# One recurrence over all eight head groups, with norms partly divided out, in a decoder layer on one core

### Which function is being tuned?

```python
bc = jnp.einsum('bti,oi->bto', value, W_bc).reshape(Bsz, Tlen, H, 4, N)
bc = bc / (jnp.sqrt(jnp.sum(bc * bc, axis=-1, keepdims=True)) + EPS)
Bz, Bx, Cz, Cx = (bc[..., 0, :], bc[..., 1, :], bc[..., 2, :], bc[..., 3, :])
u = value.reshape(Bsz, Tlen, H, DH)
def step(carry, inp):
    z, s = carry
    u_t, dt_t, k_t, Bz_t, Bx_t, Cz_t, Cx_t = inp
    dtE = dt_t[:, :, None, None]
    S = 1.0 / (1.0 + dt_t[..., None] * k_t[..., None] + (dt_t * dt_t)[..., None] * A)
    z = S[..., None] * (z - dtE * A[None, :, :, None] * s + dtE * (Bz_t[..., None] * u_t[:, :, None, :]))
    s = s + dtE * z + dtE * (Bx_t[..., None] * u_t[:, :, None, :])
    y = jnp.einsum('bhn,bhnd->bhd', Cz_t, z) + jnp.einsum('bhn,bhnd->bhd', Cx_t, s)
    return ((z, s), y)
```

### Which lines change?

The recurrence runs once for all eight groups, with rows of 2x4x128 elements per step in place of 2x4x64 in two recurrences. All casts of step widths and coefficients come first. Of the second unit's projections (`bc`, in the order of `BC_ORDER`) all are emitted between the first unit's groups. Bx and Cz are no longer scaled: the input values are multiplied by the inverse norm of Bx (`own_inputs`, turned by `u_turn`) and the outputs by that of Cz, and Bz and Cx are scaled by the ratios of their norms to these. The spread of a ratio (`rn_cast`) is now two fp32 products of 256 columns and not three bf16 products of 512. The keys stay in step order: `kt` is 16 products with the unit matrix per key, where there were four transposes, and `attend` reads its weights with a stride. The first unit's chain is issued between the operations of the second unit's groups (`beside`), and its outputs between those groups on TensorE. The skip term is worked out on VectorE; the head's transposes of the values are gone.

```diff
+BC_ORDER = [0, 1, 2, 3, 6, 7, 4, 5]
...
+                    def half_cast(bank, weights, moving, half):
+
+                        if half:
+                            pe.wait_ge(halves, made(halves))
+                        ins = pe.matmul(bank[:, half * TH:half * TH + TH], weights, moving, start=True, stop=True)
+                        ins.then_inc(*((v_full, 1) if half else (halves, one(halves))))
+
+                    def rn_cast(g, c, half):
+
+                        k = v_at[("rn", g, c)]
+                        if not half:
+                            pe.wait_ge(rn_steps, RN_STEPS * (g // UG) + RATIO_STEPS)
                             pe.wait_ge(v_free, k - 1)
-                            rows = slice(32 * c, 32 * c + 32)
-                            for part in range(3):
-                                last = pe.matmul(P[2 + k % 2][:, :], rn_pick_sb[rows, g * 128:g * 128 + 128],
-                                                 rn_parts[rows, part, :], start=(part == 0), stop=(part == 2))
-                            last.then_inc(v_full, 1)
-
-                    def kt(g):
-                        pe.wait_ge(main_steps, MAIN_STEPS * g + KEY_STEPS)
-                        for j in range(2):
-                            o = a_bank(("kt", g, j))
-                            pe.wait_ge(a_free, a_at[("kt", g, j)] - 1)
-                            for t in range(TT):
-                                last = pe.transpose(
-                                    o[:, t * 128:t * 128 + 128],
-                                    kappa_sb[:, g % 2, j, t * 128:t * 128 + 128], eye_sb[:, :])
-                            last.then_inc(a_full, 1)
+                        row = 64 * (c == CX) + 32 * half
+                        half_cast(P[2 + k % 2], rn_pick_sb[row:row + 32, g * 128:g * 128 + 128],
+                                  rn[row:row + 32, g // UG, TH:2 * TH], half)
...
+                    def u_turn(u):
+                        k = a_at[("ut", u)]
+                        pe.wait_ge(v_free, v_at[("fb", u)] + 1)
+                        pe.wait_ge(a_free, k - 1)
+                        for t in range(TT):
+                            last = pe.transpose(P[k % 2][:, t * 128:t * 128 + 128], u_own[:, t * 128:t * 128 + 128],
+                                                eye_sb[:, :])
+                        last.then_inc(a_full, 1)
...
+                    def kt(g, j):
+
+                        if j == 0:
+                            pe.wait_ge(main_steps, MAIN_STEPS * g + KEY_STEPS)
+                        o = a_bank(("kt", g, j))
+                        pe.wait_ge(a_free, a_at[("kt", g, j)] - 1)
+                        kappa = by_step(kappa_sb[:, g % 2, j, :])
+                        for ch in range(NC):
+                            t, c = divmod(ch, CT)
+                            last = pe.matmul(o[32 * c:32 * c + 32, t * 128:t * 128 + 128], kappa[:, :, ch],
+                                             eye_sb[:, :], start=True, stop=True)
+                        last.then_inc(a_full, 1)
+
+                    def kt_and_cast(g):
+
+                        kt(g, 0)
+                        rn_cast(g + 1, BZ, 0)
+                        rn_cast(g + 1, CX, 0)
+                        kt(g, 1)
+                        rn_cast(g + 1, BZ, 1)
+                        rn_cast(g + 1, CX, 1)
...
-                                kappa = kappa_sb[:, g % 2, j, ch * L:ch * L + L]
+                                kappa = by_step(kappa_sb[:, g % 2, j, :])[:, :, ch]
...
+                    for i in range(8):
+                        bc(i)
+                        if i == 4:
+                            norm_sums(0)
+                    rates()
+                    for i in range(8, 16):
+                        bc(i)
+                        if i % 4 == 0:
+                            norm_sums(i // 4 - 1)
+                    norm_sums(3)
+
+                    bc(16)
+                    rn_cast(0, BZ, 0)
+                    rn_cast(0, CX, 0)
+                    bc(17)
+                    rn_cast(0, BZ, 1)
+                    rn_cast(0, CX, 1)
+                    for g in range(UG):
+                        if g == 0:
+                            kt(0, 0)
+                            kt(0, 1)
+                            channel_cast(("fb", 0), 0)
+                            rn_cast(1, BZ, 0)
+                            bc(18)
+                            rn_cast(1, BZ, 1)
+                            bc(19)
+                            u_turn(0)
+                            rn_cast(1, CX, 0)
+                            rn_cast(1, CX, 1)
+                        elif g < UG - 1:
+                            kt_and_cast(g)
                         else:
-                            for n in range(4 * (UG - 1)):
-                                bc(UG + 1 + n // 4, n % 4)
-                                if n % 4 == 0:
-                                    norm_sums(UG + n // 4)
-                                if n in (6, 9):
-                                    outputs(0, n // 3 - 2)
-                            norm_sums(2 * UG - 1)
-                            outputs(0, 2)
-                            outputs(0, 3)
-                        rn_cast(u * UG, (BX, BZ, CZ, CX))
-                        u_blocks(u)
-                        for s in range(UG):
-                            g = u * UG + s
-                            kt(g)
-                            if s + 1 < UG:
-                                rn_cast(g + 1, (BX, BZ))
-                            fill(u, s)
-                            attend(g)
-                            if s + 1 < UG:
-                                rn_cast(g + 1, (CZ, CX))
-                            chunk_inputs(g)
+                            kt(g, 0)
+                            kt(g, 1)
+                        if g:
+                            bc(18 + 4 * g)
+                            bc(19 + 4 * g)
+                        if g == UG - 1:
+                            norm_sums(7)
+                        attend(g)
+                        chunk_inputs(g)
+                        if g < UG - 1:
+                            bc(20 + 4 * g)
+                            norm_sums(4 + g)
+                            bc(21 + 4 * g)
+                    u_blocks(0)
+
+                    rn_cast(4, BZ, 0)
+                    rn_cast(4, CX, 0)
+                    rn_cast(4, BZ, 1)
+                    rn_cast(4, CX, 1)
+                    kt(4, 0)
+                    channel_cast(("fb", 1), 0)
+                    kt(4, 1)
+                    rn_cast(5, BZ, 0)
+                    u_turn(1)
+                    rn_cast(5, BZ, 1)
+                    rn_cast(5, CX, 0)
+                    rn_cast(5, CX, 1)
+                    attend(4)
+                    chunk_inputs(4)
+                    u_blocks(1)
+
+                    kt_and_cast(5)
...
-                                step_a[:, t % 2],
-                                NT[:, 2:4, past].unsqueeze(1).to_broadcast([128, 2, 2, M]),
+                                step_a, NT[:, 2:4, past].unsqueeze(1).to_broadcast([128, 2, 2, M]),
                                 coef[:, :, now].unsqueeze(2).to_broadcast([128, 2, 2, M]),
                                 ALU.mult).then_inc(rec_steps, one(rec_steps))
-                            if t >= (1 if u else SUMS_AT) and summed < L - 1:
-                                summed += 1
-                                log_sum(u, at_step, summed)
-                            if u and t >= CHAIN_AT + 14 and chained < CHAIN_STEPS:
-                                chained += 1
-                                chain(0, chained)
...
                     def inverse_norms(u):
+
+                        under, over_ = rn[:, u, TH:2 * TH], rn[:, u, 0:TH]
                         dve.wait_ge(norm_root, u + 1)
-                        dve.tensor_scalar(rn[:, :], rn[:, :], EPS_NORM, None, ALU.add).then_inc(rn_steps, one(rn_steps))
+                        dve.tensor_scalar(rn[:, u, :], rn[:, u, :], EPS_NORM, None, ALU.add).then_inc(rn_steps, one(rn_steps))
                         dve.wait_ge(rn_steps, made(rn_steps))
-                        dve.reciprocal(rn[:, :], rn[:, :]).then_inc(rn_steps, one(rn_steps))
+                        dve.reciprocal(under, under).then_inc(rn_steps, one(rn_steps))
                         dve.wait_ge(rn_steps, made(rn_steps))
-                        dve.tensor_tensor(rn[:, :], rn[:, :], dt_sb[:, :], ALU.mult).then_inc(rn_steps, one(rn_steps))
+                        dve.tensor_tensor(under, under, over_, ALU.mult).then_inc(rn_steps, one(rn_steps))
                         dve.wait_ge(rn_steps, made(rn_steps))
-                        dve.tensor_copy(rn_parts[:, 0, :], rn[:, :]).then_inc(rn_steps, one(rn_steps))
+                        dve.tensor_tensor(under, under, dt_sb[:, TH:2 * TH], ALU.mult).then_inc(rn_steps, one(rn_steps))
```

(186 more changed lines are left out.)

485 lines of the change are left out of this document (202 added, 283 removed).

### Where does the old version spend its time?

One profiled execution on the slowest core, in us unless ns is written; L12 is line 12 of the kernel. 1 busy time (PEld: TensorE's weight loads), 2 busy tenths in 40 slices (PEclk: granted clock), 3 DMA queues, 4 the chain that ended last, 5 costly groups with the idle time before them and its releaser, 6 DMA issues. The chain is left out here.

```text
span 1482.9 us, 37519 instructions
## 1 busy us (share of the span) xinstructions
PE 1115.0 (75%) x16112; PEld 622.1 (42%) x16112; DVE 1054.5 (71%) x2456; ACT 591.6 (40%) x1152; POOL 40.8 (3%) x111
## 2 busy tenths in 40 slices
PE   2969867669596886767958889676886788867586
PEld 1425434546242442554533354254553245335453
DVE  7857779838666786873965868686496476879468
ACT  3453354442243355254225334525423443542531
POOL 0000000010000000001000000000100000000010
PEclk6776787769686586766959568566796856957688
DMA  2200000020110000002011000000101100000200
GB/s 71 66 29 3 31 16 2 3 92 1 47 43 15 17 16 16 3 3 92 1 47 57 2 17 17 15 3 19 76 0 47 57 2 17 23 9 3 93 1 8
DMA packets 15757, 40.05 MB, mean 27 GB/s; under 512 B 3378, under 2 KB 8819, under 8 KB 14547
## 3 DMA queue, kind: packets, MB, share of 16 engines
q1 hardware_dynamic: 15570, 37.42, 7.8%
HBM read 36.37 MB, written 1.05 MB: 25 GB/s over the span
## 5 line engine op out<-in xcount | busy, mean ns | idle before, releaser
L722 PE MATMUL bank<-NT,kappa_sb 32*32 32x32 f32 x8192 | 129.6, 229 | 65.8 <-issue 33.9
L722 PEld LDWEIGHTS bank<-NT,kappa_sb 32*32 32x32 f32 x8192 | 121.3, 134 | 99.9 <-issue 43.7
L663 PE MATMUL bank<-vP,wbc_sb 128*128 128x512 f32 x256 | 155.5, 693 | 0.0
L664 PE MATMUL bank<-vP,wbc_sb 128*128 128x512 f32 x256 | 142.1, 639 | 0.0
L696 PE MATMUL bank<-rn_parts,rn_pick_sb 32*128 32x512 bf16 x384 | 94.1, 585 | 42.9 <-DVE rn_parts L1114 33.6
L910 ACT ACTIVATE dX<-bank 128x256 f32<-128x256 f32 x32 | 12.3, 384 | 246.6 <-PE bank L737 246.6
L1066 DVE TENSOR_TENSOR prod<-NT,coef 128x256 f32<-128x256 f32 x248 | 104.0, 419 | 2.5
L1078 DVE TENSOR_TENSOR NT<-NT,prod 128x256 f32<-128x256 f32 x248 | 103.9, 419 | 2.1
L1194 DVE TENSOR_TENSOR winv<-bank,causal_sb 128x512 f32<-128x512 f32 x32 | 33.4, 1045 | 96.7 <-PE bank L722 96.7
L1371 ACT ACTIVATE room<-bank,coef 128x512 f32<-128x512 f32 x68 | 46.7, 687 | 138.6 <-PE bank L1299 138.5
L751 PE MATMUL bank<-winv,room 128*32 128x32 f32 x1024 | 41.0, 237 | 71.2 <-ACT NT L922 71.1
(11 more groups left out here) (221 smaller groups left out, 2172.5 us busy)
## 6 DMA issues: line engine op xcount, KB each, us to landing
wbc_sb<-in_Wbc SPq DMA_DIRECT2D x32, 512.0 KB, 3.6
NT<-in_fc1T SPq DMA_DIRECT2D x4, 2176.0 KB, 10.5
NT<-in_fc2T SPq DMA_DIRECT2D x4, 1088.0 KB, 5.3
NT<-in_xT SPq DMA_DIRECT2D x5, 256.0 KB, 3.0
xres<-in_x SPq DMA_DIRECT2D x4, 256.0 KB, 3.4
vP<-in_xT SPq DMA_DIRECT2D x4, 256.0 KB, 2.6
out_x<-room SPq DMA_DIRECT2D x4, 256.0 KB, 2.3
raw_sb<-in_heads SPq DMA_DIRECT2D x1, 512.0 KB
```

The lines of the kernel that those rows point to most:

```text
L663: pe.matmul(o[:, :], wbc_sb[:, g % 2, c, 0, :], vP[:, 0, :], start=True, stop=False)
L664: pe.matmul(o[:, :], wbc_sb[:, g % 2, c, 1, :], vP[:, 1, :], start=False, stop=True).then_inc(a_full, 1)
L722: last = pe.matmul(o[r, ch * L:ch * L + L], kappa[r, :], q[r, :], start=(j == 0), stop=(j == 1))
```

### How long did it take before?

| | us |
|---|---|
| three timed runs | 1472.43, 1479.59, 1486.06 (median 1479.59) |
| the profiled execution, its time | 1484.86 |
| its span in the trace | 1482.9 |
| PE busy in the span | 1115.0 (75%) |
| VectorE (DVE) busy | 1054.5 (71%) |
| ScalarE (ACT) busy | 591.6 (40%) |
| mean granted TensorE clock | 0.733 of full speed |

### Faster or slower?

The edit cost 1.5% of the run time.

The kernel became slower. It took 1499.87 us (median of 4 runs, 1497.6 to 1500.8) against 1476.01 us for the kernel before (4 runs, 1470.95 to 1486.06), a ratio of 1.015 with a 95% interval of 1.009 to 1.021. The forecast was 1356 us.

A forecast was written before the change was run, and what follows sets the result against it. It took a serial gap of some 50 us between the mixer's units as the removable cost: -50 + 15 + 6 - 4 = -33 us per element, -132 for four, near 1350; with new waits 1356 us, 1305 to 1425 for 8 in 10.

The forecast's parts named there:

- The gap between the units would go: Serial stretch between first unit's groups (end near 170 us) and second unit's first scaling (220.34): removed, -50 us per element.
- +15 for the projections in the first unit: First unit's groups: projections enter, early casts leave, key turns lengthen; stretch put at 86 us, +15 per element.
- +6 for the serial spread of ratios: After the first unit's groups: spreading the second unit's ratios stays serial, +6 us per element.
- The second unit would get 4 us shorter: Second unit: half the scalings go, denser writes help, 46 chain steps come in; -4 us net per element.
- The chain steps between VectorE's operations as a cost: Second unit: 46 chain steps come in, counted against the saved scalings within the -4 us net.
- The first unit would start its groups near 99 us as before: Start: joined recurrence takes 45 us in 0.73 us steps; with early casts, first unit's groups begin near 99 us.
- The 18.45 us of idle time of VectorE, counted on as slack: End of the first recurrence: VectorE idled 18.45 us, taken as room for the second recurrence joining it.
- The tail stays: After the second unit's groups: the tail was forecast unchanged.
- The strongest way to the other side: Key products run serially at low clock: 13 us more per group, not 2; 68 per element, 1620 us; no own chance.

### Why was the prediction wrong?

The forecast was 1356 us, 33 us less for each batch element, and the kernel took 1499.87. The main cause is in the four groups of the second unit: the forecast let them get 4 us shorter, and they got 23.0 us longer per batch element (60.4 to 83.4), 92 us for four. TensorE's serial queue sets their pace now. With the layout of the input values and the first unit's outputs moved to other places in that queue and the keys turned by transposes again, and nothing else of the change undone, they came down to 65.5 us, and the kernel took 1445.72 us, 0.981 of the kernel before. The rest of the miss, 90 us, is not in these groups alone: per element the start stays 10.0 us later, the tail becomes 13.0 us longer, with the moved work in it, and the groups stay 5 us longer in place of 4 shorter, while the stretch before them is 37.7 us shorter (forecast 29).

- **The gap between the units would go: -50, with +15 for the projections in the first unit and +6 for the serial spread of ratios.** Right in its sum, -29 forecast and -30.2 us measured per element, but in part by luck. From the first unit's first scaling to the second unit's inverse norms it took 79.0 us and not 86, and from there to the second unit's first scaling 14.7 and not 6 (means of the four elements); the two errors nearly cancel. With the layout of the input values moved out of the way the latter took 9.2 us.
- **The second unit would get 4 us shorter, as half the scalings go and the chain steps come in.** This step failed. It added and took away VectorE's operations, where VectorE had filled 91% of that stretch, and gave TensorE's work there no term. VectorE's busy time stayed the same in place of falling by 4 (55.20 and 55.88 us), but the stretch got 23 us longer, and VectorE waited. Three things stood in TensorE's queue ahead of the spread of the next group's norm ratios over the partitions, for which VectorE waits. The layout of the input values (6.7 us per unit, in step with ScalarE) was the costliest: moved out of the way alone it gave 46 us of the launch (1453.97 us), and the kernel was 1.3% faster than the kernel before. The first unit's outputs with their waits of 1.9 and 2.1 us for ScalarE gave 18 us when moved one group later. The turn of a group's two keys by 32 products gave 11 us when put back to eight transposes.
- **The chain steps between VectorE's operations as a cost.** Hardly a cost: with them taken out of the groups and run ahead of them, the groups got 2.1 us shorter, VectorE only waited longer, and the kernel took 1511.98 us, 12 us more.
- **The first unit would start its groups near 99 us as before.** Wrong by 9.6 us per element, 38 us of the launch. The recurrence itself was sized well (62 operations of 0.69 to 0.71 us with starts 0.73 to 0.80 apart). But the step rates of all eight groups now stand between the projections on TensorE and take 13.8 us, from 58.69 to 72.47, where four had taken 7.2. VectorE waits 5.78 us for them, and from then on it is busy without a break until the inverse norms start at 98.36 us, where they had started at 90.10. TensorE has become later too: its sums of squares end at 95.1 us and not at 88.7, so without that wait of VectorE only some 2.5 us would be won (an estimate: ScalarE's root of the sums ends at 95.85). The 18.45 us of idle time of VectorE, counted on as slack, had been a wait for TensorE's projections. This was read from the two traces; no run changed it alone.
- **The tail stays.** It grew by 2.3 us; the skip term is now on VectorE (1.4 us per half), which was not tried alone.
- **The strongest way to the other side,** key turns one after the other at 13 us more per group and 1620 us, did not come. A turn of a group takes 3.9 us at the lower clock level, 1.7 more than the eight transposes. The sum for it did not come out either: 11 us more in each of eight groups are 88 us per element, not 68.

So the forecast asked of each moved piece of work whether its engine had time, and not what it stands in front of in that engine's queue.

### What carries over to other kernels?

When work is moved onto an engine that has idle time, write down the new order of that engine's queue and ask, for every product that another engine waits for, what now stands ahead of it; a piece that waits for a third engine blocks all behind it. A busy share of 75% says nothing on this: the same products, with eight calls in another place, made the difference between 1.5% slower and 1.3% faster. If VectorE's work falls and its idle time rises by as much, look at the releaser of each wait and follow that engine back, not the one that idles. Work moved to the end of the queue is not free either: of 18 us gained in the groups here, 10.7 came back in the tail.

### What did the runs show of the hardware that was not expected?

TensorE pauses, mostly for 1 to 2 us and with nothing in the profile to wait for, in stretches of small products. The rows of TensorE's waits after the change (total us, times, longest):

```profile
PE bank L765 <- issue: 44.0, 32, 2.0
...
PE bank L780 <- issue: 31.0, 20, 2.1
```

The kernel before, the same two lines of code:

```profile
PE bank L722 <- issue: 33.9, 27, 2.4
...
PE bank L737 <- issue: 9.0, 13, 1.7
```

Between two such pauses there are often 127 or 128 product records with as many weight loads: in the kernel after 81 and 46 between those that end at 190.81 and at 194.70 us. With the smaller groups (4.8 and 4.5 us after, 5.5 before) they sum to 84.3 us against 48.4, so 36 us came with the change, in part where TensorE sets the pace. The sum does not go by the number of records alone: the kernel with all three edits has 16296 of them, 1% more than the kernel before, and still 80.9 us of such pauses (41.8, 15.4, 12.7, 9.4 and 1.6 us by line). The Trainium skill (Runtime: NRT & Kernel Launch, Instruction fetch mechanics) says that an engine's instructions are refilled in blocks of 256 and that the cost of a block's end is mostly hidden. The count of 254 to 256 instructions between pauses agrees with the block, and if the refill is what makes them, its cost is not hidden here. That it is the cause is argued from the count and was not tried by a run.

Products that fill 32 of TensorE's columns seem to run beside each other. At the upper clock level the 32 records of a key's turn (16 products) took 1.11 us, 35 ns for each record of 128 moving columns, while full-width fp32 records of 512 moving columns start 430 ns apart, which would be 107 ns for 128. So by this estimate about three of the four column groups worked at once. After TensorE had waited 4.70 us for VectorE the same turn took 1.94 us, 1.75 times as much, at a granted clock of 0.50 (207.58 to 213 us).
